# The output projection one tile ahead of the token tiles, and the first folding in 64-row matmuls

**Trace summary.** The page is one execution under the profiler, slowest core; times in us unless marked ns, Lnnn a source line. Parts: engine busy times, 40 slices in busy tenths (PEclk is TensorE's granted clock), DMA queues, the critical chain, the costliest instruction groups (busy, mean ns, idle before and its releaser), DMA issues.

```text
span 416.6 us, 7739 instructions; the slowest of 8 cores (414.6 to 416.6 us)
## 1 busy us (share of the span) xinstructions
PE 397.7 (95%) x2858; PEld 291.9 (70%) x2858; DVE 293.6 (70%) x770; ACT 247.9 (59%) x602; POOL 106.8 (26%) x179
## 2 busy tenths in 40 slices
PE   7999999999999999998999899999999999899983
PEld 4865657556565756665677778888898898667862
DVE  3577779777678888866764445798798887873364
ACT  4145487566756756586774554676785875365250
POOL 1333001030010200004910144424634637201203
PEclk9999999999999999999999999999999999899998
DMA  7931000131000000428300200000000113000000
GB/s 207 350 122 52 1 2 2 8 82 28 2 0 2 2 2 0 100 54 270 112 2 15 88 3 25 25 3 2 1 0 2 34 47 104 2 0 2 0 2 26
DMA packets 7594, 18.50 MB, mean 44 GB/s; under 512 B 1837, under 2 KB 2756, under 8 KB 6916
## 3 DMA queue, kind: packets, MB, share of 16 engines
q1 hardware_dynamic: 7556, 18.00, 14.8%
HBM read 17.73 MB, written 0.26 MB: 43 GB/s over the span
## 4 chain that ended last, share of the span: by engine, by line
PE 82%; DVE 6%; ACT 4%; POOL 2%; DMA 2%; issue 1%; SPq 1%; POOLq 0%; DVEq 0%
PE a_ps_o L834 16%; PE a_ps_s L746 15%; PE a_ps_s L812 13%; PE t_ps_w L1410 7%; PE t_ps_a L265 6%; PE t_ps_c L1432 5%; DMA a_wv<-in_a_wv 2%; PE t_ps_c L1478 2%; PE a_ps_s L325 2%; PE t_ps_w L1419 2%; PE t_ps_h L1458 1%; PE l_ps L2112 1%; ACT a_probs L931 1%; PE t_ps_x L1339 1%; PE a_ps_s L331 1%
## 5 line engine op out<-in xcount | busy, mean ns | idle before, releaser
L931 ACT ACTIVATE a_probs<-a_probs,a_negmax 128x1024 f32<-128x1024 f32 (+7 forms) x128 | 98.2, 768 | 62.2 <-DVE a_negmax L989 61.5
L989 DVE CUSTOM_DVE_ANT_0 a_probs<-a_ps_s,a_hide 128x1024 f32<-128x1024 f32 (+7 forms) x128 | 88.7, 753 | 12.4 <-PE a_ps_s L812 12.3
L834 PE MATMUL a_ps_o<-a_probs,a_v_s 128*32 128x512 f32 (+3 forms) x768 | 70.8, 491 | 0.6 <-DVE a_v_s L1003 0.6
L812 PE MATMUL a_ps_s<-a_qs,a_ks 64*128 64x512 f32 (+3 forms) x576 | 59.4, 351 | 1.0 <-DVE a_negmax L989 0.5
L812 PEld LDWEIGHTS a_ps_s<-a_qs,a_ks 64*128 64x128 f32 x576 | 46.4, 185 | 19.5 <-issue 14.6
L834 PEld LDWEIGHTS a_ps_o<-a_probs,a_v_s 128*32 128x32 f32 x768 | 20.2, 109 | 31.7 <-issue 27.2
L1594 ACT ACTIVATE t_pr<-t_ps_w,t_mx 128x78 f32<-128x78 f32 x128 | 28.8, 377 | 5.8 <-DVE t_mx L1719 5.7
L265 PE MATMUL t_ps_a<-k_wc,t_heads 128*128 128x256 f32 x128 | 30.2, 381 | 0.0
L746 PE MATMUL a_ps_s<-a_x_hi,a_w_hi 128*128 128x512 f32 (+1 forms) x68 | 27.8, 410 | 1.3 <-DVE a_x_lo L608 1.3
L1432 PE MATMUL t_ps_c<-k_vw,t_pt 128*128 128x256 f32 (+1 forms) x120 | 26.9, 379 | 0.0
L1910 POOL TENSOR_TENSOR t_pr<-t_pr,t_rsm 128x624 f32<-128x624 f32 x16 | 19.3, 1229 | 28.0 <-DVE t_rsm L1729 28.0
(11 more groups left out here) (244 smaller groups left out, 805.6 us busy)
## 6 DMA issues: line engine op xcount, KB each, us to landing
x_wkv<-in_wkv SPq DMA_DIRECT2D x3, 768.0 KB, 7.3
a_w<-in_a_w SPq DMA_DIRECT2D x8, 256.0 KB, 8.0
x_wkv<-in_w_t SPq DMA_DIRECT2D x2, 1024.0 KB, 11.4
a_xt<-in_xt SPq DMA_DIRECT2D x4, 256.0 KB, 5.8
a_wv<-in_a_wv SPq DMA_DIRECT2D x4, 256.0 KB, 8.6
x_wq_t<-in_wq_t SPq DMA_DIRECT2D x1, 1024.0 KB, 5.6
x_wout<-in_wout SPq DMA_DIRECT2D x1, 1024.0 KB, 8.2
k_wc<-in_wc SPq DMA_DIRECT2D x1, 1024.0 KB, 11.6
```

Of the source, the lines that this page charges most:

```text
L812: mm = pe.matmul(ps_s[:, h, at:at + hi - lo], ks[rows, m % 2, a, keys], qs[m % 2][rows, b, lo:hi], start=(a, b) == (0, 0), stop=a == 1)
L834: mm = pe.matmul(ps_o[rows, lo:hi], v_s[:, i % 2, k, rows], probs[:, i % 2, c // 2, at:at + hi - lo], start=j == 0, stop=last)
L931: nc.scalar.activation(probs[:, i % 2, h, lo:lo + n], probs[:, i % 2, h, lo:lo + n], ACT.Exp, bias=negmax[:, m % 2, j, h:h + 1], scale=-1. ...
L989: nc.vector.tensor_tensor_reduce(probs[:, i % 2, h, lo:lo + n], ps_s[:, h, lo:lo + n], hide[:, 0:n], -DH ** -0.5, 3.4e38, ALU.add, ALU.min ...
```

**Starting point.**

| what | us |
|---|---|
| median of 3 timed runs | 422.78 (418.9 to 438.49) |
| the profiled execution's own time | 418.43 |
| its span, slowest core | 416.6 (cores 414.6 to 416.6) |
| TensorE busy in the span | 397.7 (95%) |
| VectorE / ScalarE / GpSimd busy | 293.6 / 247.9 / 106.8 |
| TensorE's share of the chain that ended last | 82% |
| start of the scores of two tiles one behind the other (TensorE's timeline) | 290.76, 306.75 |

**Computes.**

```python
x = _layernorm(x + heads @ Wc + bc)               # output projection of self-attention
q = layer_norm(x, g_norm) @ Wq                    # 16 heads of 64
k, v = split(context @ Wkv)                       # 77 rows; a null row is put ahead of each head
attn = softmax(q @ k.T, keys hidden by the mask)  # 78 keys per head
x = _layernorm(x + layer_norm((attn @ v) @ Wout, g_out))
```

**Change tried.** In the folding, keys and values are no longer laid out as block-diagonal operands (`kbd`, `vbd`, with zeros written by GpSimd), but as plain rows (`keys_t`, `values_t`). A head takes 64 of the 128 rows; the matmuls of the two heads of a pair stand one behind the other, with different rows and different banks. Weights come in 4 items of four pairs instead of 8 of two. Value rows come in 4 items of two pairs, 78 partitions x 1024 columns, instead of 10 blocks; ScalarE copies them to `rows`, and SyncE's queue moves each head to its place in `vw0`, in 25 pieces. The first weighing waits for them.

In the tiles, the output projection and its residual and norm statistics run one tile ahead (`PROJECT = -1`); two tiles' projections thus lie ahead of turn 1. Two of the four w items stand behind the second half of the first projection. At the end, the first item of the second folding moves ahead of a transposition.

```diff
-    N_W = NP0 // 2 * DC
-    ITEMS = ([("k", 0), ("k", 1), ("k", 2), ("v", 0), ("v", 1), ("v", 2)] + [("w", i) for i in range(N_W)]
-             + [("vw", i) for i in range(B * len(BLK))])
+    GROUP, QUAD, COUPLE = 3, 4, 2
+    ITEMS = ([("k", 0), ("k", 1), ("k", 2), ("v", 0), ("v", 1), ("v", 2)] + [("w", i) for i in range(NP0 // QUAD * DC)]
+             + [("vw", i) for i in range(NP0 // COUPLE)])
+    BEFORE = ((), (), (0,), (1,), (2,), (3,), (), (4, 5), (6,), (7,), (), (8, 9), (10,), (11,))
...
     def tensor(self, pe, lo, hi):
...
                 for at, pair in enumerate(pairs):
-                    self.taken(pe, pair // self.GROUP)
-                    mm = pe.matmul(bank[:, at * self.COLS2:(at + 1) * self.COLS2], given.wq_t[:, pair, e * P:(e + 1) * P],
-                                   self.kbd[:, pair].rearrange("p b j -> p (b j)"), start=True, stop=True)
+                    for h in range(2):
+                        rows = slice(h * DH, (h + 1) * DH)
+                        mm = pe.matmul(self.couple(n)[:, h, at * J0:(at + 1) * J0], given.wq_t[rows, pair, e * P:(e + 1) * P],
+                                       self.keys_t[rows, pair, :], start=True, stop=True)
...
-                meet = pairs_of_block(c, rows, J0, NP0)
-                for p in meet:
-                    at = P + c - self.COLS2 * p
-                    mm = pe.matmul(bank[0:rows, 0:D], self.vbd[:, p, b, at:at + rows], given.wout[:, p, :],
-                                   start=p == meet[0], stop=p == meet[-1])
+                for at in range(self.COUPLE):
+                    pair = i * self.COUPLE + at
+                    for h in range(2):
+                        rows, lo = slice(h * DH, (h + 1) * DH), h * 512 + at * D
+                        mm = pe.matmul(self.wide(n)[0:J0, lo:lo + D], self.values_t[rows, pair, :], given.wout[rows, pair, :], start=True, stop=True)
...
+    def move_rows(self, sp):
+        for i in range(NP0 // self.COUPLE):
+            self.taken(sp, self.N_VW + i)
+            for h in range(2 * self.COUPLE * i, 2 * self.COUPLE * (i + 1)):
+                for lo, hi in self.pieces_of_head(h):
+                    row = h * J0 + lo
+                    sp.dma_start(self.keep.vw0[row % P:row % P + hi - lo, 0, row // P, :], self.rows[lo:hi, h, :]).then_inc(self.moved, 16)
...
     def scalar(self, act, lo, hi):
...
-                self.nc.scalar.mul(high, of, DH ** -0.5).then_inc(self.high, 1)
+                for h in range(2):
+                    ins = self.nc.scalar.mul(high[:, :, h], of[:, :, h], DH ** -0.5)
+                ins.then_inc(self.high, 1)
             elif self.ITEMS[n][0] == "vw":
...
-                self.nc.scalar.copy(self.keep.vw0[0:rows, 0, i, :], self.bank(n)[0:rows, 0:D]).then_inc(self.by_a, 1)
+                heads = slice(2 * self.COUPLE * i, 2 * self.COUPLE * (i + 1))
+                self.nc.scalar.copy(self.rows[0:J0, heads, :].rearrange("p (a h) n -> p a h n", h=2),
+                                    self.wide(n)[0:J0].rearrange("p (h a n) -> p a h n", h=2, n=D)).then_inc(self.by_a, 1)
...
-            start.tensor(pe, start.IN_BLOCK, start.N_VW)
+            start.tensor(pe, start.IN_BLOCK, start.IN_BLOCK + 2)
             start.out_projection(pe, 0, 1)
+            start.tensor(pe, start.IN_BLOCK + 2, start.N_VW)
...
             def out_projection(n, t, half):
-                if half == 0:
-                    pe.wait_ge(xnt_lo, n)
+                if half == 0 and n == 1:
+                    pe.wait_ge(res1, 1)
+                elif half == 0:
+                    pe.wait_ge(xnt_lo, n - 1)
                 start.project_heads(pe, n, half)
...
             def turn_queries(n, t):
-                pe.wait_ge(res1, n + 1)
+                pe.wait_ge(res1, min(n + 2, NT))
...
             def turn(at, u):                      # TensorE
                 at(turn_hidden, FORWARD)
                 at(scores, SCORE)
-                if u > 0:
-                    at(out_projection, 0, 0)
+                at(out_projection, PROJECT, 0)
                 at(feed_forward, FORWARD)
                 at(turn_x2, HIDDEN)
-                if u > 0:
-                    at(out_projection, 0, 1)
+                at(out_projection, PROJECT, 1)
                 if u == 0:
-                    start.tensor(pe, first, first + 5)
+                    start.tensor(pe, first, first + 1)
                     at(turn_queries, 0)
+                    start.tensor(pe, first + 1, first + 2)
                 if u == 1:
-                    start.tensor(pe, first + 5, first + 9)
+                    start.tensor(pe, first + 2, first + 4)
...
             last(turn_hidden, NT - 3)
+            folding.tensor(pe, 0, 1)
             last(turn_x2, NT - 2)
-            folding.tensor(pe, 0, 1)
...
             def turn(at, u):                      # ScalarE
-                if u == 1:
-                    start.scalar(act, first + 5, first + 9)
                 at(turned_x2, HIDDEN)
                 at(hidden_values, HIDDEN)
-                if u > 0:
+                if u == 0:
                     at(queries_of, 0)
+                    start.scalar(act, first, first + 1)
+                else:
+                    at(queries_of, PROJECT)
                 at(turned_x3, FORWARD)
+                if u == 1:
+                    start.scalar(act, first + 2, first + 4)
+                at(turned_queries, 0)
                 if u == 0:
-                    start.scalar(act, first, first + 2)
-                    at(queries_of, 0)
-                    start.scalar(act, first + 2, first + 5)
-                at(turned_queries, 0)
+                    start.scalar(act, first + 1, first + 2)
+                    at(queries_of, PROJECT)
                 at(turned_probs, SCORE)
-                if u == 1:
-                    start.scalar(act, first + 9, first + 10)
...
             def turn(at, u):                      # VectorE
                 if u == 0:
-                    start.vector(dve, start.IN_BLOCK, start.N_VW)
+                    start.vector(dve, start.IN_BLOCK, start.IN_BLOCK + 2)
                     at(residual_1, 0)
+                    start.vector(dve, start.IN_BLOCK + 2, start.N_VW)
                     at(x1_of, 0)
+                    at(residual_1, PROJECT)
                     at(queries_low, 0)
+                    at(x1_of, PROJECT)
                     return
...
-                at(residual_1, 0)
+                at(residual_1, PROJECT)
                 at(x3_of, FORWARD)
-                at(x1_of, 0)
+                at(x1_of, PROJECT)
```

More of the change, by code:

```diff
@@ L191, in __init__ @@
         self.nc, self.keep, self.given = nc, keep, given
-        self.kbd = Room(nc, *keep.vw0_late).sb("x0_kbd", [P, NP0, B, self.COLS2])
+        self.keys_t = Room(nc, *keep.vw0_late).sb("x0_keys_t", [P, NP0, J0])
         self.top = base
-        self.vbd_place = (self.top - 4 * NP0 * B * self.SPAN) // 32 * 32
-        self.vbd = Room(nc, self.vbd_place, self.top).sb("x0_vbd", [P, NP0, B, self.SPAN])
+        self.vbd_place = (self.top - 4 * NP0 * self.ROOM) // 32 * 32
+        self.values_t = Room(nc, self.vbd_place, self.top).sb("x0_values_t", [P, NP0, J0])
         self.wk0_lo_place = (self.vbd_place - 4 * B * DC * W0) // 32 * 32
         self.wk0_lo = Room(nc, self.wk0_lo_place, self.vbd_place).sb("x0_wk0_lo", [P, B, DC, W0], F32R)
+        self.rows = Room(nc, self.wk0_lo_place - 4 * H0 * D, self.wk0_lo_place).sb("x0_rows", [P, H0, D])
         self.heads = Room(nc, self.top, nc.sbuf_usable_end).sb("t0_heads", [P, NP0, S])
@@ L203, in __init__ @@
         self.made, self.by_v, self.by_a, self.high = t.sem("x0_made"), t.sem("x0_by_v"), t.sem("x0_by_a"), t.sem("x0_high")
+        self.moved = t.sem("x0_moved")
         self.x_in = [t.sem("t0_x_in_%d" % i) for i in range(2)]
@@ L217, in use, with couple, wide @@
     def use(self, ps_s, ps_o, done, projected):
-        self.banks = ([ps_s[:, h, S:] for h in range(2)] + [ps_s[:, 0, 0:512], ps_s[:, 0, 512:S], ps_s[:, 1, 512:S]]
-                      + [ps_o[:, i * 512:(i + 1) * 512] for i in range(2)])
+        self.ps_s = ps_s
+        self.over = (ps_o, ps_s[:, 1, 512:])
         self.done, self.projected = done, projected
[L223 to L229, removed]
-    def bank(self, n):
-        return self.banks[self.place(n)]
+    def bank(self, n):
+        return self.ps_s[:, n % 2, S:]
+    def couple(self, n):
+        lo = (512, S)[(n - self.FIRST_W) % 2]
+        return self.ps_s[:, :, lo:lo + self.QUAD * J0]
+    def wide(self, n):
+        return self.over[(n - self.N_VW) % 2]
     def bank_free(self, pe, n):
[L236 to L239, removed]
+        if n == self.FIRST_W:
+            pe.wait_ge(self.scored[0], self.scored[1])
+        if n == self.N_VW:
             pe.wait_ge(self.done[0], self.done[1])
-        elif self.place(n) >= 2:
-            pe.wait_ge(self.scored[0], self.scored[1])
+        for i in self.BEFORE[n]:
```

(83 more changed lines are left out.)

12 lines of the change are left out of this document (3 added, 9 removed).

**After the run.** New time over old: 1.0076, so slower.

The change makes the kernel slower: the ratio to the kernel before is 1.0076, 95% interval 1.0054 to 1.0099, about 3.2 us (medians of 20 executions 423.27 and 420.06 us; ratios here and below compare undisturbed executions alone, since in some executions of either kernel the cores of a die show a lower granted clock and take some per cent longer). The profiled execution of the changed kernel took 419.33 us, the lowest of its 20 times, and its span is 417.5 us, 0.9 us more than before; so the traces are read stage by stage, on all cores. They show a part of the loss only. A core's span is 417.1 us on average in this execution, with a mean granted clock of 0.992; over the 15 undisturbed executions it is 418.8 us, with 0.988.

What follows compares the result with a forecast made beforehand. TensorE was taken to set the time in the token stage, with savings only in the folding and the waits. Terms -5.9 - 3 + 3.5 + 1.5 = -3.9 us, from 418.4 to 418.9, gave 414.5 us, range 410 to 420.

Steps and rivals of the forecast that it cites:

- The folding saves 5.9 us, all on the chain: Folding: 64-row matmuls side by side need half the columns, saving 2.2 us on key weights and 3.7 on value rows.
- The transfers cost nothing unless things go wrong: Row transfers before the first weighing: no term in the sum, only in the slower ending of about 424 us.
- the branch on how the time could end slower: 64-row weight loads keep the folding at its old time and the first weighing waits for 25 transfers: about 424 us.
- The scores of tile 1 queue behind ScalarE's copies, 3.5 us: First turns: turned_queries(1) queues behind two 1024-column ScalarE copies and the normalised row of tile 2; 3.5 us charged.
- Projecting a tile ahead fills the waits at the first tiles and the end, 3 us: First two tiles' waits (1.07, 0.96 us) filled, most of the end's 1.27 by moving folding item 0: 3 us saved.
- The turn without a projection costs 1.5 us: The turn that has no projection left is bounded by VectorE: 1.5 us added.

**Why the prediction was wrong.**

The prediction was 414.5 us, 3.9 us faster; the kernel became 0.76% slower, about 3.2 us.

The main cause is the way the folded value rows reach their place. They go by 25 transfers out of one queue, SyncE's, which issued 13 of them one behind the other, one about every 0.76 us, after ScalarE's third copy of value rows; with 2.29 us for the last to land, the first weighing could not start until 35.4 us after the first folding matmul, on every core. It had been 31.2, and with one projection more in that stretch, as the change has it, but no such transfers it was 32.95. With four transfers in place of the 25 and the rest of the program unchanged (they bring other rows, about the same bytes, so the values of the cross-attention are left out) the kernel took 0.9991 of the time before (0.9969 to 1.0013): the loss is gone. Between the 3.9 us gained that were forecast and the 3.2 lost lie 7.1 us; about 3.6 of them go with the transfers, and the others lie in the forecast's own terms, below.

Point by point:

- **The folding saves 5.9 us, all on the chain.** This is the step that failed, in both halves. In size: it saved 3.8 us by the start times. The value rows gave 3.3 of the forecast 3.7 (7.3 us before, 4.0 after), but the key weights went from 4.3 to 3.9 us instead of giving 2.2. A record of 64 rows and 78 columns took 61 ns in sequence (32 in 1.94 us), two of them 122 ns, where one of 128 rows and 156 columns took 136. The forecast took half the columns for half the time, from the scores of the self-attention, read as 24 records of 512 columns in 2.53 us. That row merges 12 records of 512 columns, 6 of 384 and 6 of 128, with float32r operands, which the folding's are not; none is as short as 78. What differs for the key weights is the loads: one of 64 x 128 took 188 ns, one of 128 x 128 had taken 190, and there were twice as many. The Trainium skill, "TensorE: Matmul & The Clock Gate", section "LDWEIGHTS (loading the stationary operand)", says that a weight load goes by its columns and not by its rows; the trace agrees, with these 188 and 190 ns. That the loads set the pace is inferred from this; no run separates them. In place: half of the value rows stood beside the chain even in the kernel before. While their first 18 records ran, from 229.1 to 233.0 us, the chain there went through the norm of tile 0, and only the later ones lay on it (that chain, start, duration, what):

```profile
229.30 0.43 DVE t_r L1697
...
241.98 1.73 PE a_ps_o L342 x8
```

  In all, the folding's matmuls on the chain went from 7.9 to 4.9 us, 3.0 less and not 5.9, and behind them the chain up to the first weighing came to run through a row copy and the queue.
- **The transfers cost nothing unless things go wrong.** The sum has no term for them. They stood only in the branch on how the time could end slower, about 424 us, if the folding kept its old time and the first weighing waited for the transfers. That branch came near the measured 423.3, and its second condition held; its first held for the key weights alone, so the near number is partly luck. The trace of the kernel before had a price. SyncE's timeline there, 215 to 285 us:

```profile
226.48 0.60 SPq L275 DMA_DIRECT2D k_wk<-x_hide  x1
227.13 0.56 SPq L253 DMA_DIRECT2D t_xb<-in_x  x1
227.73 0.43 SPq L1188 DMA_DIRECT2D o_hide<-in_hide  x1
```

  Each issue held the queue for 0.43 to 0.60 us. At that price 25 transfers are 11 to 15 us of queue, with half of them behind the last copies; measured were 0.75 us in the median, 19.7 in all. The Trainium skill, "DMA: Bandwidth & Descriptors", section "Rules for kernel authors", advises to join many small transfers into a large one and calls those under 64 KB mostly overhead. The trace agrees in direction: the pieces have 6 to 78 KB, and the four of 256 to 384 KB (128 rows of 2 or 3 KB), at about 0.5 us an issue, held up nothing; but the ten pieces above 64 KB cost as much to issue as the smaller ones.
- **The scores of tile 1 queue behind ScalarE's copies, 3.5 us.** Right, and about the right size: a wait of 2.71 us and, on seven of eight cores, a slower clock behind it (scores of tile 1 to the end of their projection 8.6 instead of 7.0 us). But with the 25 transfers it cost nothing by itself, since the weighing waited longer anyway: with the turned queries and probabilities of that turn put ahead of the copies, and nothing else, the kernel was no faster, 1.0112 of before (1.0070 to 1.0154), its scores 2.35 us earlier and its wait for the transfers 5.8 us. With four transfers the same order took it from 0.9991 to 0.9933 (0.9901 to 0.9964).
- **Projecting a tile ahead fills the waits at the first tiles and the end, 3 us.** Of the first two, 0.54 us of 2.03 was left. The one at the end, 1.27 us, went, but new ones took a part of it: 0.5 us net where the clock was full in both kernels. That is 2.0 us. On six of eight cores the clock had fallen at the end, and no longer did; there the change gained more than forecast, 21.8 us instead of mostly 24.0 in that stretch.
- **The turn without a projection costs 1.5 us.** Right in kind, but given without a row, and too small: the turn gave back 1.0 us (14.98 us instead of 15.99 between the scores of the last two tiles) of the 3.45 that a projection takes, a cost of 2.4. Its wait is 1.01 us for VectorE's quantised rows, 0.62 for ScalarE and 0.27 for VectorE, and on some cores the clock falls there too; then the turn is 16.6 us long, more than one with a projection.

The projection a tile ahead, on the old folding without transfers, came out at 0.9997 (0.9972 to 1.0022): what it gained at the first tiles and the end, it gave back in the turn without a projection. With the new folding alone the kernel took 1.0137 (1.0080 to 1.0193): the slow old matmuls had covered the latency of the first norms, and 6.7 us of idle time stood where 2.0 had been. Together the two came out at 1.0076; whether the projection ahead softens the loss of the folding is not settled, since the intervals of 1.0137 and 1.0076 overlap. The traces show 1.7 of the 3.6 us that four transfers gain. The rest fits the clock: in the executions compared 58 of 120 cores of the changed kernel have a mean granted clock of 0.985 or less, against 9 of 56 with four transfers and 20 of 176 before. Why it falls so often with the 25 transfers stays open.

**What to carry to other kernels.**

Before compute is replaced by transfers, read from the queue's own timeline what one issue costs, multiply by the number of transfers behind the last producer, and add the landing: that sum is a chain like any other (here 13 issues and a landing, 11.5 us). Before a saving of matmul time is counted, look whether these matmuls lie on the chain. When two stalls lie one behind the other, mending the first alone moves the wait to the second, and can make it longer if the mending delays what the second waits for. Matmuls that are made faster in a latency gap only open the gap. And halved columns need not halve the time when the records are doubled: here 3.9 us were left of 4.3.

**What the runs showed of the hardware that was not expected.**

- SyncE's queue took about the same time for an issue whatever its size: 25 pieces of 6 to 78 KB, 0.56 us at the least, 0.75 in the median, one of 1.88; four of 256 to 384 KB took 0.46 to 0.51 us.
- The granted clock fell behind an idle time of 2.70 us on seven of the eight cores in the profiled execution, and not on the eighth, with the same instructions and waits; with four transfers it fell on six of eight. 5.8 us of idle brought it down on all eight.
- Two 64-row matmul records of 78 columns, in different halves of the rows, took 122 ns together, only a tenth less than one full-height record of 156 columns (136 ns). At 256 columns, with weights of 78 columns, a 64-row record took 125 ns in sequence, 0.58 of the 216 of a full-height one.
